# Collection stage of a GNN kernel: node numbers as rows turned by TensorE, three sum banks, list work moved

## The chip, the core and the metric

The kernel runs on one core of a Trainium2 chip. The metric is the device time of one execution in microseconds (us). Each time is the median of several runs; one further execution is recorded by the hardware profiler, and all rows below come from that one.

The engines are named as in the profile: PE is TensorE's matmuls and PEld its weight loads, DVE is VectorE, ACT is ScalarE, POOL is GpSimd, SP is SyncE (here it only issues DMAs). A trailing q (SPq, ACTq) marks an engine's sequencer, which issues DMAs and loads registers.

## The reference

A graph of 6250 nodes and 100000 edges, features 128 wide. The edges come sorted by their receiving node. A first layer sums the edge features by receiving node and runs an MLP on the sums, and then two attention layers follow (four heads of 32):

```python
recv_agg  = segment_sum(edge_attr_128, dst, 6250)          # 100000 x 128 -> 6250 x 128
collected = concat([recv_agg, x, broadcast(u)])            # 128 + 128 + 16
x = layernorm(x + (relu(collected @ W1 + b1) @ W2 + b2))
h = relu(tconv(x, src, dst, edge_weight, ...))             # softmax over the edges of each node
x = layernorm(x + relu(tconv(h, src, dst, edge_weight, ...)))
```

The change touches only how `recv_agg` is made, and the small preparations for the attention layers that run beside it.

## The kernel before

The program is a sequence of stages with a barrier of all engines between them: a table stage (0 to 38 us), the collection (`collect_stage`, to some 327 us), the update (MLP, layer norm and projections), and the two attention layers with a projection between them. Only `collect_stage` is changed.

The collection works in **bodies** of 384 consecutive edges (`BE`, three tiles of 128). A window is 32 consecutive nodes (`WN`); the sums of all windows stay in SBUF (`agg_all`). A body adds its edges to one window and the two behind it at most; which edges start a body, and which window it adds to, stands in a list made by the table stage. There are 43 **rounds** of eight bodies (`NS`), 344 bodies in all. A round has two **halves** of four bodies (`PART`). What each engine does for a body k:

- SP waits until the body of the round before has left slot k of an SBUF ring (`summed`) and issues the load of 384 x 128 floats, 192 KB, into it (L357).
- ACT issues the load of the 384 receiving-node numbers of the body, as 128 partitions of 12 bytes (L392). At the first body of a half it waits for `away_there`, which says that VectorE has read the numbers loaded into the same buffer two halves before.
- DVE, once per half, makes the one-hot weights of the next half (`mark`, called in `step` behind the first add of a half): it waits for the four loads (`node_in`), subtracts the window's first node (L438, `away_there`) and compares with 0 to 31 (L441, `hot`).
- PE waits for the one-hot weights, for a free PSUM bank (`added`), and for the rows (`rows_in`), and runs three matmuls of 128 x 32 weights by 128 x 128 rows in fp32, two passes each (L488, `summed`). Banks go round by `k % DEEP`, with `DEEP = 4`, so a body waits for the add of the body four before it.
- DVE adds the bank to the window's place in `agg_all` (L450, `added`). The windows of neighbouring bodies overlap, so each add also waits for the one before.

The order of the work on an engine is the order of the code. `rounds` runs an engine's loop, with tasks put in ahead of given rounds (its argument `between`). At the start of a round an engine loads the list values that it needs (`listed_bodies`, L221).

Beside the sums, the stage prepares lists for the attention layers, a chain that passes from engine to engine. PE computes places (`move`, ahead of round 0) that ACT copies out (`take_moves`, 1) and POOL gathers by; PE transposes the gathered fields (`turn`, 8), ACT copies them (`take_fields`, 9), PE finds the ends of runs (`find_ends`, 11), ACT copies these (`take_ends`, 12), POOL computes rows of -1 and large negative numbers from them (`cut_row` and others, L334 to L345), PE transposes the spots (`turn_spots`, 16), and ACT copies them (`take_spots`, 17). SP fills a table in DRAM (`fill`, 3), and stores the finished lists into it (`store_lists`, 21: one store at L366 and nine at L372). DVE scales attention weights and sums them per head (`shape_weights`, 14, L464 to L469).

Of the kernel before, what the change touches and what calls it, by code (L numbers as in the profile page):

```python
# [9 lines left out]
ALU = mybir.AluOpType  # L10
ACT = mybir.ActivationFunctionType
AX = mybir.AxisListType

P = 128
NODES, EDGES, FEAT, HEADS = 6250, 100000, 128, 4
HC = FEAT // HEADS
# [7 lines left out]
SCALE = float(HC) ** -0.5  # L24
# [5 lines left out]
NWIN = NW * GW  # L30
BT = 3
BE = BT * P
EP = TABLE * P
NS = 8
# [10 lines left out]
G = 32  # L45
# [6 lines left out]
KEPT = 100  # L52
FIELDS = 3

QW = FEAT + HEADS
# [137 lines left out]
def last_round(eng, m):  # L193

    return eng.value_load(m["atab"][0:1, 1, NWIN:NWIN + 1], min_val=NWIN // NS - 1, max_val=CHUNK // NS - 1)
# [32 lines left out]
def collect_stage(nc, m):  # L228
# [1 line left out]
    bank, agg_all, ident, ones, after, tile_marks, wall, ball, web, wins = (m[k] for k in (  # L230
        "bank", "agg_all", "ident", "ones", "after", "tile_marks", "wall", "ball", "web", "wins"))

    DEEP, PART, SHARE = 4, NS // 2, (KEPT + NWIN) // 2
    FIRST = 4
    PUT = 2 * P + 2
    with ExitStack() as c, ExitStack() as inner:
        def sb(name, shape, dt=F32):
            return c.enter_context(nc.sbuf_tensor(f"c_{name}", shape, dt))
# [3 lines left out]
        def sem(name):  # L242
# [5 lines left out]
        records = spare[:, 0:TCAP // G * FIELDS * G].bitcast(I32).rearrange("p (g x) -> p g x", x=FIELDS * G)  # L248
# [7 lines left out]
            m["skip"][0:1, got_at + n * TCAP:got_at + (n + 1) * TCAP] for n in range(4))  # L256
        filled = m["wide"][0:TCAP // G, NWIN * FEAT + CHUNK // 2:NWIN * FEAT + CHUNK // 2 + CHAIN]

        node = sb("node", [P, 2, PART, BT])
        away_of = sb("away_of", [P, 2, PART, BT])  # L260

        edge_no = sb("edge_no", [P, CH])
# [7 lines left out]
        rows_in = [sem(f"rows_in{k}") for k in range(NS)]  # L270
        node_in = [sem(f"node_in{g}") for g in (0, 1)]
        fetched, codes_out = sem("fetched"), [sem(f"codes_out{g}") for g in (0, 1)]
        (away_there, hot, summed, added, cleared, coded, moves_ps, taken, turned, fielded, ends_ps, ends, cut, shaped,
         filled_out, lists_out, spotted, spots_ps) = (sem(n) for n in (
            "away_there", "hot", "summed", "added", "cleared", "coded", "moves_ps", "taken", "turned", "fielded", "ends_ps",
            "ends", "cut", "shaped", "filled_out", "lists_out", "spotted", "spots_ps"))
        block = inner.enter_context(nc.Block())

        def sum_bank(k):
            return bank[k % DEEP]  # L280

        def field(t, x):
            return got[:, t, :].rearrange("p (e k) -> p e k", k=FIELDS)[:, :, x:x + 1].rearrange("p e k -> p (e k)")
# [2 lines left out]
        def _(pool):  # L286
            n = [0]

            def step(ins):

                n[0] += 1
                ins.then_inc(coded, 1)
                pool.wait_ge(coded, n[0])

            def codes(t):
                node_of, out = field(t, 2), put[:, t % 2, :]
# [47 lines left out]
            step(pool.tensor_copy(last_row[:, TCAP - 1:TCAP], apart[:, TCAP - 1:TCAP]))  # L344
            step(pool.tensor_tensor(last_row[:, 0:TCAP - 1], apart[:, 0:TCAP - 1], cut_row[:, 1:TCAP], ALU.add))  # L345
            pool.sem_inc(cut, 1)
            for g in (0, 1):
                pool.wait_ge(codes_out[g], 32 * ((CH + 1 - g) // 2))

        @block.sync  # L350
        def _(sp):
            def begin(at, more):
                at.edges = listed_bodies(nc, m, sp, at.r, 0, EP - BE)

            def step(at, k, left):
                sp.wait_ge(summed, at.body(k + 1))
                sp.dma_start(ring[:, k, :, :], m["edge_attr"][bass.ds(at.edges[k], BE), :].rearrange(  # L357
                    "(p t) f -> p t f", t=BT)).then_inc(rows_in[k], 16)

            def fill():  # L360
                sp.wait_ge(filled_out, 1)
                sp.dma_start(m["chain"], filled).then_inc(filled_out, 16)

            def store_lists():
                sp.wait_ge(fielded, 6)
                sp.dma_start(m["trec"], records).then_inc(lists_out, 16)  # L366
                sp.wait_ge(filled_out, 17)
                sp.wait_ge(cut, 1)
                table = m["chain"].rearrange("(a g) x -> a g x", a=1)

                def store(row, at):
                    sp.dma_start(table[:, :, at:at + G], row.rearrange("a (g t) -> a g t", t=G)).then_inc(lists_out, 16)  # L372

                for h in range(HEADS):
                    store(first_row, h * (G + 1) + 1)
                    store(last_row, (HEADS + h) * (G + 1))
                store(cut_row, 2 * HEADS * (G + 1))

            rounds(sp, m, step, begin, last_round, ((3, fill), (21, store_lists)))
            sp.wait_ge(lists_out, 16 * (2 + 2 * HEADS))  # L380

        @block.scalar
        def _(act):
# [3 lines left out]
            def step(at, k, left):  # L387
                g, b = k // PART, k % PART
                if b == 0:

                    act.wait_ge(away_there, at.value(2, g + 1))
                act.dma_start(node[:, g, b, :], m["drec"][bass.ds(at.edges[k], BE)].rearrange("(p t) -> p t", t=BT)  # L392
                              ).then_inc(node_in[g], 16)

            def row_parts(row):
# [25 lines left out]
            def take_spots():  # L421
                act.wait_ge(spots_ps, 1)
                for b, groups in ((0, FIRST * P // G), (1, (TCAP - FIRST * P) // G)):
# [2 lines left out]
                                   ).then_inc(fielded, 1)  # L426

            rounds(act, m, step, begin, last_round,
                   ((1, take_moves), (9, take_fields), (12, take_ends), (17, take_spots)))

        @block.vector
        def _(dve):
            def mark(at, h):

                g, bodies = h % 2, slice(h % 2 * PART, (h % 2 + 1) * PART)
                windows_of = m["wlist"][:, bass.ds(at.body(h * PART), PART)]
                dve.wait_ge(node_in[g], at.value(16 * PART, 16 * PART * (1 + h // 2)))
                dve.scalar_tensor_tensor(away_of[:, g, :, :], repeat(windows_of.unsqueeze(2), 2, BT), -float(WN),  # L438
                                         node[:, g, :, :], ALU.mult, ALU.add).then_inc(away_there, 1)
                dve.wait_ge(away_there, at.value(2, h + 3))  # L440
                dve.tensor_tensor(onehot[:, bodies, :, :].rearrange("p b t n -> p (b t) n"),  # L441
                                  repeat(m["iota_n"][:, 0:WN].unsqueeze(1), 1, PART * BT),
                                  repeat(away_of[:, g, :, :].rearrange("p b t -> p (b t)").unsqueeze(2), 2, WN),
                                  ALU.is_equal).then_inc(hot, 1)

            def add(at, k):
                dve.wait_ge(summed, at.body(k + 1 + NS))
                dve.wait_ge(added, at.body(k + NS))
                here = merged(agg_all[0:BT * WN, bass.ds(at.windows[k], 1), :])
                dve.tensor_tensor(here, here, sum_bank(k)[0:BT * WN, 0:FEAT], ALU.add).then_inc(added, 1)  # L450

            def begin(at, more):
                at.windows = listed_bodies(nc, m, dve, at.r, 1, NWIN - 1)

            def step(at, k, left):
                add(at, k)
                if k % PART == 0 and left >= PART:
                    mark(at, k // PART + 1)

            def shape_weights():  # L460
                dve.wait_ge(m["loaded"], 16 * 10)
                both = [(w, of) for w in (0, 1) for of in (wall[w], ball[w])]
                for n, (w, of) in enumerate(both):
                    dve.tensor_scalar(of[:, 0:FEAT], of[:, 0:FEAT], SCALE, None, ALU.mult).then_inc(shaped, 1)  # L464
                for n, (w, of) in enumerate(both):
                    dve.wait_ge(shaped, 4 if n < 2 else 2 + 2 * n)
                    dve.tensor_tensor(mixed[n % 2][:, :], of[:, 0:FEAT], web[w][:, :], ALU.mult).then_inc(shaped, 1)
                    dve.wait_ge(shaped, 5 + 2 * n)
                    dve.tensor_reduce(of[:, FEAT:QW], mixed[n % 2][:, :].rearrange("p (h c) -> p h c", h=HEADS), AX.X, ALU.add  # L469
                                      ).then_inc(shaped, 1)  # L470

            dve.sem_inc(added, NS)
            dve.sem_inc(away_there, 2)
            dve.memset(agg_all[:, SHARE:NWIN, :], 0.0).then_inc(cleared, 1)
            mark(Round(dve, dve.snap(last_round(dve, m) * 0)), 0)
            dve.wait_ge(cleared, 2)
            rounds(dve, m, step, begin, last_round, ((14, shape_weights),))
            dve.wait_ge(shaped, 12)

        @block.tensor  # L480
        def _(pe):
            def step(at, k, left):
                pe.wait_ge(hot, at.value(2, k // PART + 1))
                pe.wait_ge(added, at.body(k + 1 + NS - DEEP))
                pe.wait_ge(rows_in[k], at.turns(16, k))

                for t in range(BT):
                    last = pe.matmul(sum_bank(k)[t * WN:(t + 1) * WN, 0:FEAT], onehot[:, k, t, :], ring[:, k, t, :],  # L488
                                     start=True, stop=True, tile_position=(0, t * WN))
                last.then_inc(summed, 1)  # L490
# [36 lines left out]
                last.then_inc(spots_ps, 1)  # L527

            pe.sem_inc(summed, NS)
            rounds(pe, m, step, None, last_round, ((0, move), (8, turn), (11, find_ends), (16, turn_spots)))  # L530

        inner.close()
        nc.clear_and_free_semaphores(sems)
# [1579 lines left out]
```

## Time and profile before

| What | us |
|---|---|
| median of three runs | 3131.45 (3130.98 to 3133.41) |
| the profiled execution | 3133.3, span 3130.8 |
| first add of the collection starts | 46.4 |
| last add of the collection starts | 325.9 |

The page of the profile gives busy shares over the whole span, and the collection is only its first tenth, so the page says little on it: the first four of the forty equal slices hold it. What is read instead are views of this stretch: busy time by windows, and timelines of single engines, in which a row joins neighbouring instructions of one kind (x24 at L488 is four bodies: three matmuls in two passes each).

### The profile page before, as it was taken

How to read it: one execution, taken by the hardware profiler on the slowest of the kernel's cores; microseconds unless marked ns; L12 is line 12 of the kernel's file. 1: busy time of each engine (PE TensorE's matmuls, PEld its weight loads, DVE VectorE, ACT ScalarE, POOL GpSimd, SP SyncE). 2: the span in 40 equal slices, each digit the busy share in tenths (PEclk: the TensorE clock that was granted, in tenths of full speed). 3: DMA queues.
4: the chain of work that ended last, by engine and by line, in shares of the span. 5: the costliest groups of instructions: out<-in, count | busy, mean ns of one | idle time of the engine just before them, and what ended most of it. 6: DMA issues, size and time to landing. Idle time of an engine off the chain costs nothing. (4 is left out here: it accounts for less than half of the span.)

```text
span 3130.8 us, 65560 instructions
## 1 busy us (share of the span) xinstructions
PE 2128.5 (68%) x14712; PEld 1739.5 (56%) x14713; DVE 1981.0 (63%) x5172; ACT 1169.5 (37%) x3603; POOL 1925.3 (61%) x2138
## 2 busy tenths in 40 slices
PE   5566899974777777667667565566666666666750
PEld 3334799963666666555555443455555555555550
DVE  5555222234777777777777564577777777777767
ACT  1000355541444444444444432244444444434443
POOL 3600122237777777777777356777777777777726
PEclk6655899985666666666666576566666666666655
DMA  7789211124444444444444513444444444444442
GB/s 214 221 256 270 96 37 38 37 67 133 126 132 132 125 132 132 131 131 131 133 131 119 50 43 100 132 131 132 132 132 129 127 132 124 131 130 131 116 39 82
DMA packets 274897, 384.84 MB, mean 123 GB/s; under 512 B 120652, under 2 KB 206620, under 8 KB 274524
## 3 DMA queue, kind: packets, MB, share of 16 engines
q0 software_dynamic: 80768, 220.05, 25.1%
q1 hardware_dynamic: 144476, 163.04, 16.5%
q10 hardware_dynamic: 49536, 0.55, 0.9%
q14 instruction: 87, 0.71, 0.1%
q8 instruction: 30, 0.49, 0.1%
HBM read 360.42 MB, written 23.02 MB: 122 GB/s over the span
## 5 line engine op out<-in xcount | busy, mean ns | idle before, releaser
L1353 POOL DMA_INDIRECT wide<-kv,a_source x1664 | 1628.2, 978 | 513.3 <-issue 479.3
L1388 PE MATMUL psum<-wide,a_hot 128*128 128x136 f32 x3328 | 774.2, 401 | 138.3 <-DVE acc L1588 136.9
L1377 PE MATMUL psum<-wide,a_hot_t 128*128 x4992 | 648.9, 282 | 251.6 <-DVE a_product L1505 218.5
L1388 PEld LDWEIGHTS psum<-wide,a_hot 128*128 128x128 f32 x3328 | 661.5, 286 | 188.3 <-DVE acc L1588 119.7
L1377 PEld LDWEIGHTS psum<-wide,a_hot_t 128*128 128x128 bf16 x4992 | 518.2, 117 | 392.7 <-issue 309.6
L1588 DVE TENSOR_TENSOR acc<-acc,psum 128x136 f32 x1664 | 488.4, 294 | 263.7 <-issue 51.0
L1454 ACT ACTIVATE a_hot<-iota_n,a_spot 128x128 f32<-128x128 f32 x1664 | 526.6, 390 | 36.4 <-PE psum L1388 36.2
L1505 DVE TENSOR_TENSOR a_product<-psum,wide 128x512 f32<-128x512 f32 x416 | 286.9, 690 | 375.5 <-DMA wide<-kv,a_source 246.3
L1446 ACT ACTIVATE a_edge_q<-psum 128x16 f32<-128x16 f32 x416 | 76.6, 184 | 1128.5 <-PE psum L1388 1006.6
L1458 ACT ACTIVATE a_hot<-a_hot,ones 128x512 f32<-128x512 f32 x416 | 300.2, 722 | 13.6
L1508 DVE TENSOR_REDUCE a_score<-a_product 128x16 f32<-128x512 f32 x416 | 286.2, 688 | 14.2
L1565 DVE TENSOR_TENSOR wide<-wide 128x512 f32<-128x512 f32 x416 | 284.4, 684 | 0.0
L488 PE MATMUL psum<-acc 128*32 128x128 f32 x2064 | 163.1, 394 | 112.6 <-DVE wide L450 92.5
L488 PEld LDWEIGHTS psum<-acc 128*32 128x32 f32 x2064 | 103.0, 151 | 172.4 <-DVE wide L450 88.2
L450 DVE TENSOR_TENSOR wide<-wide,psum 96x128 f32 x344 | 96.9, 282 | 102.7 <-PE psum L488 80.9
L1140 DVE TENSOR_TENSOR acc<-psum,acc 128x128 f32<-128x128 f32 x49 | 14.3, 292 | 225.0 <-PE psum L995 225.0
L980 PE MATMUL psum<-skip,w1x 128*128 (+1 forms) x784 | 154.4, 279 | 0.6 <-ACT acc L1041 0.5
L1106 POOL TENSOR_TENSOR acc<-acc 128x128 f32<-128x128 f32 x49 | 22.4, 456 | 211.3 <-DMA acc<-in_x 211.3
L981 PE MATMUL psum<-acc,w1a 128*128 128x128 f32 x784 | 152.1, 276 | 0.0
L1102 POOL COPY acc<-wide 128x512 f32 (+1 forms) x49 | 29.9, 611 | 172.4 <-POOLq L534 170.8
L1394 PE MATMUL psum<-ident,a_score 128*128 128x128 f32 x52 | 24.0, 462 | 157.2 <-DVE a_score L1524 156.4
L980 PEld LDWEIGHTS psum<-skip,w1x 128*128 128x128 f32 x784 | 119.6, 193 | 4.5 <-issue 4.5
(264 smaller groups left out, 2199.9 us busy)
## 6 DMA issues: line engine op xcount, KB each, us to landing
acc<-in_edge_attr SPq DMA_DIRECT2D x344, 192.0 KB, 3.4
a_place<-places SPq DMA_DIRECT2D x104, 512.0 KB, 3.8
wide<-kv,a_source POOLq DMA_INDIRECT x1664, 2.9
kv<-acc SPq DMA_DIRECT2D x49, 128.0 KB, 1.7
kv<-p_pairs SPq DMA_DIRECT2D x24, 256.0 KB, 2.1
c_node<-drec ACTq DMA_DIRECT2D x344, 1.5 KB
a_cut<-breaks SPq DMA_DIRECT2D x208, 8.1 KB
acc<-in_x SPq DMA_DIRECT2D x49, 64.0 KB, 1.8
```

The lines of the kernel that those rows point to most:

```text
L488: last = pe.matmul(sum_bank(k)[t * WN:(t + 1) * WN, 0:FEAT], onehot[:, k, t, :], ring[:, k, t, :], start=True, stop=True, tile_position=(0 ...
L980: pe.matmul(hid_out(k, j), w1x[:, j * P:(j + 1) * P], x1t[:, bass.ds(w * P, P)], start=True, stop=False)
L981: last = pe.matmul(hid_out(k, j), w1a[:, j * P:(j + 1) * P], agg_t[k], start=False, stop=True)
L1353: pool.indirect_dma_start(out=ring[:, at.b, n, :], out_offset=None, in_=kv[:, :], in_offset=bass.IndirectOffsetOnAxis(ap=source[at.b][:, n ...
L1377: last = pe.matmul(query_out(q)[:, t, :], hot_t[:, b, q * QUAD + t, :], rows, start=(s == 0), stop=(s == SPLIT - 1), skip_group_check=True)
L1388: last = pe.matmul(sum_out(q, t), hot[q % 2][:, t, :], ring[:, (at.b + back) % 2, q * QUAD + t, LEAD:KV], start=True, stop=True, skip_grou ...
L1454: away = act.activation(hot[q % 2][:, t, :], iota_n[:, :], ACT.Abs, bias=spot[b][:, q * QUAD + t:q * QUAD + t + 1])
L1458: act.activation(hot[q % 2][:, :, :].rearrange("p t e -> p (t e)"), hot[q % 2][:, :, :].rearrange("p t e -> p (t e)"), ACT.Relu, bias=ones ...
L1505: dve.tensor_tensor(product[:, :, :], query_out(q)[:, :, 0:FEAT], ring[:, at.b, here, 0:FEAT], ALU.mult).then_inc(multiplied, 1)
L1508: dve.tensor_reduce(score[at.b][:, :, here].rearrange("p h t -> p t h"), product[:, :, :].rearrange("p t (h c) -> p t h c", h=HEADS), AX.X ...
L1565: dve.tensor_tensor(values, values, repeat(here[:, :, LEAD:LEAD + HEADS].unsqueeze(3), 3, HC), ALU.mult).then_inc(weighted, 1)
L1588: dve.tensor_tensor(here, here, sum_out(q, t), ALU.add).then_inc(added, 1)
```

## The change

1. Node numbers of a body are loaded as one row of 1536 bytes into one partition (`node_row`, four partitions for the four bodies of a half). PE turns them (`turn_nodes`): three matmuls per half, whose weights are 4 x 128 numbers taken from the rows and whose moving operand is a 4 x 4 identity, into PSUM bank 7. It stands ahead of the first body of each half, for the next half, and waits for the four rows and for `away_there`. DVE's mark waits for `nodes_turned` and reads PSUM; ACT's loads wait for `nodes_turned` in place of `away_there`.
2. `DEEP` is 3. Since 8 is no multiple of 3, `since(k)` gives how many bodies ago the bank was last used: 2 for k = 0 and 1, else 3.
3. `store_lists` is gone from SP. POOL issues the same stores after its rows are done.
4. `shape_weights` is gone from DVE. POOL does it in 28 steps (the sum per head by halving), after the stores.
5. Tasks stand at other rounds: PE `turn` 8 to 5, `find_ends` 11 to 10; ACT `take_fields` 9 to 8, `take_ends` 12 to 13, `take_spots` 17 to 19.

```diff
-    DEEP, PART, SHARE = 4, NS // 2, (KEPT + NWIN) // 2
+    DEEP, PART, SHARE = 3, NS // 2, (KEPT + NWIN) // 2
...
-        node = sb("node", [P, 2, PART, BT])
+        node_row = sb("node_row", [PART, 2, BE])
...
+        def since(k):
+
+            return next(n for n in range(1, NS) if (k - n) % NS % DEEP == k % DEEP)
+
+        def node_out(g):
+            return bank[7][:, 0:BT * PART]
...
+            def shape_weights():
+                pool.wait_ge(m["loaded"], 16 * 10)
+                for w in (0, 1):
+                    for of in (wall[w], ball[w]):
+                        step(pool.tensor_scalar(of[:, 0:FEAT], of[:, 0:FEAT], SCALE, None, ALU.mult))
+                        step(pool.tensor_tensor(mixed[w][:, :], of[:, 0:FEAT], web[w][:, :], ALU.mult))
+                        halves = mixed[w][:, :].rearrange("p (h c) -> p h c", h=HEADS)
+                        for c in (HC // 2, HC // 4, HC // 8, HC // 16):
+                            step(pool.tensor_tensor(halves[:, :, 0:c], halves[:, :, 0:c], halves[:, :, c:2 * c], ALU.add))
+                        step(pool.tensor_tensor(of[:, FEAT:QW].unsqueeze(2), halves[:, :, 0:1], halves[:, :, 1:2], ALU.add))
...
             pool.sem_inc(cut, 1)
+
+            def store(row, at):
+                pool.dma_start(table[:, :, at:at + G], row.rearrange("a (g t) -> a g t", t=G)).then_inc(lists_out, 16)
+
+            table = m["chain"].rearrange("(a g) x -> a g x", a=1)
+            pool.wait_ge(filled_out, 17)
+            pool.wait_ge(cut, 1)
+            for h in range(HEADS):
+                store(first_row, h * (G + 1) + 1)
+                store(last_row, (HEADS + h) * (G + 1))
+            store(cut_row, 2 * HEADS * (G + 1))
+            pool.wait_ge(fielded, 6)
+            pool.dma_start(m["trec"], records).then_inc(lists_out, 16)
+            shape_weights()
+            pool.wait_ge(lists_out, 16 * (2 + 2 * HEADS))
...
-            rounds(sp, m, step, begin, last_round, ((3, fill), (21, store_lists)))
-            sp.wait_ge(lists_out, 16 * (2 + 2 * HEADS))
+            rounds(sp, m, step, begin, last_round, ((3, fill),))
...
-                    act.wait_ge(away_there, at.value(2, g + 1))
-                act.dma_start(node[:, g, b, :], m["drec"][bass.ds(at.edges[k], BE)].rearrange("(p t) -> p t", t=BT)
+                    act.wait_ge(nodes_turned, at.value(2, g + 1))
+                act.dma_start(node_row[b:b + 1, g, :], m["drec"][bass.ds(at.edges[k], BE)].rearrange("(a e) -> a e", a=1)
                               ).then_inc(node_in[g], 16)
...
-                   ((1, take_moves), (9, take_fields), (12, take_ends), (17, take_spots)))
+                   ((1, take_moves), (8, take_fields), (13, take_ends), (19, take_spots)))
...
-                dve.wait_ge(node_in[g], at.value(16 * PART, 16 * PART * (1 + h // 2)))
+                dve.wait_ge(nodes_turned, at.value(2, h + 3))
                 dve.scalar_tensor_tensor(away_of[:, g, :, :], repeat(windows_of.unsqueeze(2), 2, BT), -float(WN),
-                                         node[:, g, :, :], ALU.mult, ALU.add).then_inc(away_there, 1)
+                                         node_out(g).rearrange("p (t b) -> p b t", b=PART), ALU.mult, ALU.add
+                                         ).then_inc(away_there, 1)
...
-            rounds(dve, m, step, begin, last_round, ((14, shape_weights),))
-            dve.wait_ge(shaped, 12)
+            rounds(dve, m, step, begin, last_round)
...
+            def turn_nodes(at, h):
+
+                g = h % 2
+                pe.wait_ge(node_in[g], at.value(16 * PART, 16 * PART * (1 + h // 2)))
+                pe.wait_ge(away_there, at.value(2, h + 2))
+                rows = node_row[:, g, :].rearrange("b (p t) -> b t p", t=BT)
+                for t in range(BT):
+                    last = pe.matmul(node_out(g)[:, t * PART:(t + 1) * PART], rows[:, t, :], ident[0:PART, 0:PART],
+                                     start=True, stop=True, skip_group_check=True)
+                last.then_inc(nodes_turned, 1)
+
             def step(at, k, left):
+                if k % PART == 0 and left >= PART:
+                    turn_nodes(at, k // PART + 1)
                 pe.wait_ge(hot, at.value(2, k // PART + 1))
-                pe.wait_ge(added, at.body(k + 1 + NS - DEEP))
+                pe.wait_ge(added, at.body(k + 1 + NS - since(k)))
...
             pe.sem_inc(summed, NS)
-            rounds(pe, m, step, None, last_round, ((0, move), (8, turn), (11, find_ends), (16, turn_spots)))
+            pe.sem_inc(nodes_turned, 2)
+            turn_nodes(Round(pe, pe.snap(last_round(pe, m) * 0)), 0)
+            rounds(pe, m, step, None, last_round, ((0, move), (5, turn), (10, find_ends), (16, turn_spots)))
```

## Rows read from the trace of the kernel before

**Rows 1.** Instructions of line 450: duration in ns (min/median/max), first and last start

```profile
L450 DVE TENSOR_TENSOR wide<-wide,psum x344: 271/284/285, 46.4 to 325.9; 96x128 f32 x172
```

**Rows 2.** Windows: stretch, us, busy PE PEld DVE ACT POOL (instructions), PEclk, DMA, GB/s

```profile
46.40:326.00 279.60, 171.42 (x2104) 109.44 (x2098) 156.49 (x526) 4.64 (x10) 59.81 (x75) 0.58 0.87 250
209.90:315.30 105.40, 69.58 (x876) 43.17 (x876) 62.50 (x216) 0.00 (x0) 0.00 (x0) 0.58 0.95 273
```

**Rows 3.** Timeline of DVE, 226 to 234.5 us: start, us, what, idle before and its end

```profile
227.44 0.28 DVE L450 TENSOR_TENSOR wide<-wide,psum 96x128 f32 x1 [1.14 <-PE psum L488]
...
233.17 0.28 DVE L450 TENSOR_TENSOR wide<-wide,psum 96x128 f32 x1 [1.13 <-PE psum L488]
```

**Rows 4.** Timeline of PE, 218 to 226 us

```profile
219.65 1.08 PE L488 MATMUL psum<-acc 128*32 128x128 f32 x12 [0.72 <-DVE wide L450]
...
222.98 1.93 PE L488 MATMUL psum<-acc 128*32 128x128 f32 x24 [0.61 <-DVE wide L450]
```

**Rows 5.** Timeline of PE, 92 to 120 us, with two tasks

```profile
91.84 1.93 PE L488 MATMUL psum<-acc 128*32 128x128 f32 x24 [1.11 <-DVE wide L450]
93.69 3.26 PE L509 MATMUL psum<-ident,skip 128*128 128x128 f32 x14
96.88 1.47 PE L488 MATMUL psum<-acc 128*32 128x128 f32 x24
...
114.08 5.13 PE L517 MATMUL psum<-ident,skip 128*1 128x128 f32 x27
```

**Rows 6.** Timeline of PE behind the collection, 326 to 334 us

```profile
327.15 3.54 PE L958 MATMUL psum<-u_c,w1u 16*128 16x1 f32 x16 [1.95 <-PEq L534]
```

**Rows 7.** Timeline of PE, 155.0 to 158.8 us, around the third task

```profile
154.74 1.47 PE L488 MATMUL psum<-acc 128*32 128x128 f32 x21
156.14 1.76 PE L526 MATMUL psum<-ident,skip 128*128 128x128 f32 x7
157.83 1.29 PE L488 MATMUL psum<-acc 128*32 128x128 f32 x15
```

**Rows 8.** Timeline of SP, 182 to 196 us

```profile
183.34 8.86 SPq L372 DMA_DIRECT2D chain<-skip  x9
```

**Rows 9.** Timeline of DVE, 182 to 200 us

```profile
190.30 0.17 DVE L438 SCALAR_TENSOR_TENSOR c_away_of<-wide,c_node 128x12 f32<-128x12 f32 x1 [3.41 <-DMA c_node<-drec]
...
196.91 0.28 DVE L450 TENSOR_TENSOR wide<-wide,psum 96x128 f32 x1 [4.67 <-PE psum L488]
```

**Rows 10.** Timeline of DVE, 137 to 149 us

```profile
141.89 0.28 DVE L450 TENSOR_TENSOR wide<-wide,psum 96x128 f32 x1 [0.21 <-PE psum L488]
...
143.81 0.28 DVE L467 TENSOR_TENSOR c_mixed<-wall,web 128x128 f32<-128x128 f32 x1
...
144.33 2.01 DVE L467 TENSOR_TENSOR c_mixed<-ball,web 128x128 f32<-128x128 f32 x1
...
147.49 0.28 DVE L450 TENSOR_TENSOR wide<-wide,psum 96x128 f32 x1 [0.83 <-issue]
```

**Rows 11.** Timeline of POOL, 130 to 150 us

```profile
129.21 0.80 POOL L303 TENSOR_TENSOR c_away<-c_away 128x127 f32<-128x127 f32 x1
```

**Rows 12.** Instructions of line 392, and who waited for them (us, times)

```profile
L392 ACTq DMA_DIRECT2D c_node<-drec x344: 339/339/1099, 39.4 to 317.4; - x172
...
  DVE c_away_of L438: 18.3, 22
```

**Rows 13.** Instructions of line 1313, an attention layer's row load of 1584 bytes

```profile
L1313 SPq DMA_DIRECT2D a_link<-chain x52: 233/234/347, 694.8 to 2942.5; - x52
```

**Rows 14.** DMA queues from 209.9 to 315.3 us: packets, MB, share of 16 engines

```profile
q1 hardware_dynamic: 20900, 28.55, 84.2%
q10 hardware_dynamic: 20573, 0.23, 10.9%
```

**Rows 15.** Timeline of ACT, 92 to 160 us

```profile
158.88 1.34 ACTq L392 DMA_DIRECT2D c_node<-drec  x3
```

**Rows 16.** DMA issues (page, part 6): count, KB each, us to landing

```profile
acc<-in_edge_attr SPq DMA_DIRECT2D x344, 192.0 KB, 3.4
```

More of the change, by code:

```diff
@@ L272, in collect_stage @@
         fetched, codes_out = sem("fetched"), [sem(f"codes_out{g}") for g in (0, 1)]
-        (away_there, hot, summed, added, cleared, coded, moves_ps, taken, turned, fielded, ends_ps, ends, cut, shaped,
+        (nodes_turned, away_there, hot, summed, added, cleared, coded, moves_ps, taken, turned, fielded, ends_ps, ends, cut,
          filled_out, lists_out, spotted, spots_ps) = (sem(n) for n in (
-            "away_there", "hot", "summed", "added", "cleared", "coded", "moves_ps", "taken", "turned", "fielded", "ends_ps",
-            "ends", "cut", "shaped", "filled_out", "lists_out", "spotted", "spots_ps"))
+            "nodes_turned", "away_there", "hot", "summed", "added", "cleared", "coded", "moves_ps", "taken", "turned", "fielded", "ends_ps",
+            "ends", "cut", "filled_out", "lists_out", "spotted", "spots_ps"))
         block = inner.enter_context(nc.Block())
@@ L362, in fill @@
                 sp.dma_start(m["chain"], filled).then_inc(filled_out, 16)
[L364 to L377, printed above, removed]
-            rounds(sp, m, step, begin, last_round, ((3, fill), (21, store_lists)))
-            sp.wait_ge(lists_out, 16 * (2 + 2 * HEADS))
+            rounds(sp, m, step, begin, last_round, ((3, fill),))
         @block.scalar
@@ L458, in step @@
                     mark(at, k // PART + 1)
[L460 to L470, printed above, removed]
             dve.sem_inc(added, NS)
```

## The prediction

> **What bounds the kernel now.** Only the collection changes, so I read its stretch alone: first the view by windows, then VectorE's timeline (DVE), then TensorE's (PE), then the groups that waited. The first add of the collection starts at 46.4 us and the last at 325.9 [rows 1]: 279.5 us for 43 rounds of eight bodies, 6.50 a round. The windows show the DMA engines 87% busy and the granted clock at 0.58 over the whole, and in the stretch from 209.9 to 315.3, where no task falls in, PE at 69.6 us of 105.4 and DVE at 62.5 [rows 2]: 18 rounds of 5.86, and nothing is full. In VectorE's timeline one round, from the add at 227.44 to that at 233.17, takes 5.73; of it 1.41 (1.13 of idle and the 0.28 of the add before) passes at the round's end, where VectorE's sequencer loads list values [rows 3]. So in quiet rounds VectorE's chain of adds, two marks and one list load is the bound (5.73 of 5.86). The rest of the 6.50 is lost in a few places: the list stores on SP, the weights on VectorE, PE's tasks, and waits for node numbers.
>
> **TensorE now.** Two bodies take 1.08 us and four 1.93 [rows 4]: a further body costs (1.93 - 1.08) / 2 = 0.425, two passes of 0.213. A round is 8 x 0.425 = 3.40, far under 5.73. This is the lower of the clock's two levels, 1.2 GHz (0.58 is near one half of 2.4): behind the fourteen dense passes at 93.69, four bodies take 1.47 [rows 5].
>
> **The turns (added, on PE).** Each half of a round gets three matmuls of 4 x 128 weights against 4 columns, in fp32 two passes each: six weight loads. No row has this shape. The 16-row weights with one column at 327.15 take 3.54 / 16 = 0.22 a pass [rows 6], as much as the body's pass, so few rows and columns save nothing: 6 x 0.213 = 1.28. The edges come from tasks between bodies. The seven passes at 156.14 stand between a body that ends at 154.74 + 1.47 = 156.21 and one that starts at 157.83 [rows 7]: 1.62, less one pass 1.41. The fourteen at 93.69 stand between 91.84 + 1.93 = 93.77 and 96.88: 3.11, less eight passes 1.41 [rows 5]. A body alone lasts 0.65 (1.08 - 0.425) against its pitch of 0.425, so the end that I measured from can lie 0.22 behind the point at which the next body would have begun: at most 1.63. Between 1.41 and 1.63 I take the middle, 1.52. At the higher clock I take 0.85, an estimate (six passes at half of 0.213, and the edges at up to 0.22).
>
> **The sum.** A round on PE becomes 3.40 + 2 x 1.52 = 6.44, over VectorE's 5.73. TensorE becomes the bound, and its terms alone make the time; what VectorE and SP lose today no longer counts, as long as it fits into 0.7 us a round.
> - First add: one turn more stands in the start chain, 46.4 + 0.8 = 47.2 (estimate: a turn less what the faster loading of rows gives back; -0.5 to +1.6).
> - 343 bodies x 0.425 = 145.8. 84 turns x 1.52 = 127.7.
> - PE's tasks stay, at other rounds: 3.3 and 5.1 [rows 5], 1.8 [rows 7], together 10.2.
> - Behind the tasks the clock is higher for a while. I take four rounds that then go at VectorE's 5.73: 4 x 0.7 = -2.8 (0 to -6).
> - Heavier DMA and POOL traffic at odd places: +1 (0 to +4).
>
> Sum 281.9, last add at 329.1 instead of 325.9: +3.2. Stages behind it don't change. The profiled execution took 3133.3, so 3136.5; it lay 1.85 above the median of 3131.45, so about 3135.
>
> **What the other edits bring.** All of these lie on VectorE, SP, ACT or POOL, beside a PE that is now the bound; without that cover they are gains, which the second case below needs.
> - Stores leave SP: nine of them held SP for 8.86 us [rows 8], and VectorE waited 3.41 and 4.67 behind that [rows 9]; worth up to 8.1. On POOL ten issues delay nothing that others wait for before the last wait of the stage.
> - Weights leave VectorE: between the adds at 141.89 and 147.49 lie 5.60 [rows 10], 4.2 more than a round's end needs. On POOL 28 steps at up to 0.80 (the 128 x 127 product) [rows 11] are some 22 us, ended long before 325. They may hold VectorE: while POOL worked, one product there took 2.01 against 0.28 [rows 10]. At one lock of 0.3 to 1.7 in each of up to eight marks this costs 2 to 8 us without cover, 0 with it.
> - Node numbers as rows: today VectorE waits for them 18.3 us, in 22 places; an issue takes 339 ns [rows 12]. A row of similar size elsewhere is issued in 233 ns [rows 13], and the 12-byte packets held 10.9% of the DMA engines [rows 14], which comes free. VectorE's mark then waits for a turn that stood a whole half earlier: nothing.
> - PE now waits at each half's head for the rows and for the mark of that half. Behind that wait stand all bodies of the half. The mark is done early; the rows are the third rival.
> - Three banks instead of four: a body waits for the add three bodies earlier, two at k = 0 and 1. In front of k = 0 stands a turn, and for k = 1 the add it needs is 1.5 us old. Nothing at the lower clock; VectorE's bound hides it at the higher one (0 to +0.2 a round).
> - List pieces at other rounds: ACT's tasks find their PE work done two or three rounds before, where it now sat in wait of PE with node loads queued behind. Cover as above; some 3 us without it.
>
> **Rivals.**
> 1. *The turn is hidden, VectorE stays the bound* (faster). If the busier PE is granted the higher clock, a round on PE is 8 x 0.21 + 2 x 0.85 = 3.4 (the body too at half its price). Then 42 rounds x 5.73 + 4.3 = 245, and of the losses there remain PE's tasks (about 8) and POOL's locks (4): 257, last add at 304, -22: 3110. For it: the clock did rise behind dense passes [rows 5]. Against it: 0.58 with PE busy two thirds of the quiet stretch [rows 2], the turns stream four columns only, and the sixteen passes at 327.15 kept the slow pitch [rows 6].
> 2. *Loads slip under the matmuls before them.* Then a turn has no edges, 1.28: 84 x 0.24 = -20, 3115. The rows speak against it: at both edges of the two tasks weights of the next shape came late, 1.41 where six passes are 1.28, if not more [rows 5, 7].
> 3. *The chain of node rows becomes the bound* (slower). The rows of a half are asked for only when the turn two halves before is done. Four issues at some 0.45 (three took 1.34 [rows 15]) 1.8, landing, and the next turn 1.52 must fit into 6.44: from a landing of 3.1 us on this chain decides. The nearest row, the 192 KB transfers in the same stretch, lands in 3.4 [rows 16]; with 0.50 an issue that is 6.9 a round, 43 x 0.45 = +19: 3154. Against it: a single packet should land sooner than 384 rows, and today's chain, with 128 small packets a load, fits into 5.86 in most rounds [rows 2, 12].
> 4. *It does little*: the turn costs 1.45 or so and the time stays within 4 us of 3131.
>
> The Trainium skill, in "TensorE: Matmul & The Clock Gate", section "Architectural detail: the array is 16× 32×32, not 1× 128×128", says that TensorE's queue can pull weight loads ahead of matmuls still under way. By that rule the second rival is what happens, and the sum would be 3115; the traced edges show no such gain, so it gets a small chance.
>
> **Chances.** Forecast 0.47, own range 3126 to 3145 (the turn at 1.41 to 1.63 is 18.5 us wide); first rival 0.20, second 0.06, third 0.19, fourth 0.08. A difference under 0.2% (6.3 us) can't be told from none here. A turn of 1.55 is enough for slower: 84 x 0.03 = 2.7. So of the forecast's 0.47 some 0.17 is slower, 0.27 the same, 0.03 faster. Faster: 0.20 + 0.06 + 0.03 + 0.02 = 0.31. Same: 0.27 + 0.05 = 0.32. Slower: 0.17 + 0.19 + 0.01 = 0.37. The range from 3109 to 3154 leaves out the far halves of the first and the third rival, about 2 in 10.
>
> **What would show it.** PE without idle time through the rounds, VectorE's adds waiting for PE more than the 0.2 they show now, rounds of 6.4, and a start of the body behind a turn 1.5 us late: the forecast. Rounds of 5.7, PE idle ahead of bodies for VectorE, clock above 0.7: first rival. PE idle ahead of a turn, put down to the node row's DMA: third. SP without an 8.9 us stretch of stores and VectorE without the 5.6 us at round 14 should be seen in any case. The forecast is wrong if a turn costs under 1.3 or rounds hold less than 6.2 us.

## The result

The changed kernel takes 3144.32 us (median of six runs, 3141.80 to 3148.23) against 3133.05 (six runs, 3130.98 to 3137.43): a ratio of 1.0037, 95% interval 1.0024 to 1.0049. That is 11.3 us slower, where about 3.6 were forecast. TensorE is the bound as forecast, with rounds of 6.45: 43 of them are 277.4 of the 290.1 us between the first add and the last, and the rest lies in single places. The profiled execution took 3148.23, the slowest of the six; its span is 3146.5.

The adds of the collection, which answer to [rows 1]: the last one starts at 337.8 in place of 325.9, 11.9 later. The spans of the two profiled executions differ by 15.7 (3146.5 - 3130.8): 11.9 of it are there at the last add, the other 3.8 lie behind it, where nothing was edited.

```profile
L468 DVE TENSOR_TENSOR wide<-wide,psum x344: 271/284/285, 47.7 to 337.8; 96x128 f32 x172
```

The windows over the collection and over its quiet part, to [rows 2]; columns as there:

```profile
46.40:338.10 291.70, 283.91 (x2620) 222.40 (x2619) 152.44 (x514) 5.59 (x13) 74.07 (x113) 0.52 0.78 240
210.00:320.00 110.00, 110.00 (x1023) 88.20 (x1022) 58.35 (x205) 0.00 (x0) 0.00 (x0) 0.50 0.80 246
```

In the quiet part TensorE is busy for 110.00 of 110.00 us, at the lower clock throughout (0.50, where 0.58 stood), and the DMA engines fell from 0.95 to 0.80: the bound has moved. VectorE's timeline shows a round from the add at 240.27 to that at 246.73, 6.46 us, with idle time for PE in each half, where [rows 3] had 5.73:

```profile
240.27 0.28 DVE L468 TENSOR_TENSOR wide<-wide,psum 96x128 f32 x1 [0.96 <-PE psum L506]
...
243.59 0.28 DVE L468 TENSOR_TENSOR wide<-wide,psum 96x128 f32 x1 [1.15 <-PE psum L506]
...
246.73 0.28 DVE L468 TENSOR_TENSOR wide<-wide,psum 96x128 f32 x1 [0.96 <-PE psum L506]
```

TensorE's timeline there: four bodies, a turn, four bodies, and no idle time between them. A half is 245.91 - 242.69 = 3.22; less four bodies of 0.427 each ((1.93 - 0.65) / 3, from groups of four bodies and of one), a turn costs 1.51. Of this, 1.37 pass from the turn's start to that of the next body (244.54 to 245.91), 0.23 for each of the six passes.

```profile
242.69 1.93 PE L506 MATMUL psum<-acc 128*32 128x128 f32 x24
244.54 1.44 PE L494 MATMUL psum<-ident,c_node_row 4*128 4x4 f32 x6
245.91 1.93 PE L506 MATMUL psum<-acc 128*32 128x128 f32 x24
```

The weight loads of the same turn wait 0.38 before the first, with nothing that the profile shows in their way:

```profile
244.54 1.35 PEld L494 LDWEIGHTS psum<-ident,c_node_row 4*128 4x128 f32 x6 [0.38 <-issue]
```

Now the places that cost more than a round's 6.45. At the start the first turn behind a body waits for its rows:

```profile
46.81 1.93 PE L506 MATMUL psum<-acc 128*32 128x128 f32 x24
50.61 1.44 PE L494 MATMUL psum<-ident,c_node_row 4*128 4x4 f32 x6 [1.87 <-DMA c_node_row<-drec]
51.98 1.93 PE L506 MATMUL psum<-acc 128*32 128x128 f32 x24
```

The first task (round 5) makes a half of 84.40 - 77.98 = 6.42, 3.2 too long, and nothing is faster behind it:

```profile
77.98 1.93 PE L506 MATMUL psum<-acc 128*32 128x128 f32 x24
79.84 3.25 PE L527 MATMUL psum<-ident,skip 128*128 128x128 f32 x14
83.03 1.44 PE L494 MATMUL psum<-ident,c_node_row 4*128 4x4 f32 x6
84.40 1.93 PE L506 MATMUL psum<-acc 128*32 128x128 f32 x24
```

The second (round 10) does bring the higher clock for a while (the granted clock reads 1.00 from 120 to 124 us and 0.50 again from 126): the half from 120.89 to 123.38 takes 2.49, and a turn's passes take 1.20 in place of 1.44.

```profile
115.15 4.67 PE L535 MATMUL psum<-ident,skip 128*1 128x128 f32 x28
119.75 1.21 PE L494 MATMUL psum<-ident,c_node_row 4*128 4x4 f32 x6
120.89 0.86 PE L506 MATMUL psum<-acc 128*32 128x128 f32 x18
121.90 0.42 PE L506 MATMUL psum<-acc 128*32 128x128 f32 x6 [0.15 <-DVE wide L468]
122.25 1.20 PE L494 MATMUL psum<-ident,c_node_row 4*128 4x4 f32 x6
123.38 0.85 PE L506 MATMUL psum<-acc 128*32 128x128 f32 x18
```

While GpSimd works on its long rows (130.06 to 153.31 us, rounds 12 to 14), six of VectorE's compares in a row take 1.04 to 1.86 in place of 0.56, and the next one, at 153.25, takes 0.56 again. TensorE waits for the add behind them. The kernel before has these rows too (132.41 to 156.28); there one compare took 2.32. Two of GpSimd's instructions, two of the compares, and TensorE's waits:

```profile
130.06 2.07 POOL L353 TENSOR_TENSOR skip<-skip 1x895 f32<-1x895 f32 x1
151.55 1.76 POOL L363 TENSOR_TENSOR skip<-c_apart,skip 1x895 f32<-1x895 f32 x1
```

```profile
130.69 1.86 DVE L459 TENSOR_TENSOR acc<-iota_n,c_away_of 128x384 f32<-128x384 f32 x1
142.26 1.78 DVE L459 TENSOR_TENSOR acc<-iota_n,c_away_of 128x384 f32<-128x384 f32 x1
```

```profile
133.37 1.50 PE L506 MATMUL psum<-acc 128*32 128x128 f32 x18 [0.62 <-DVE wide L468]
135.11 0.65 PE L506 MATMUL psum<-acc 128*32 128x128 f32 x6 [0.23 <-DVE wide L468]
```

In round 18 two bodies wait for their own edge rows:

```profile
177.28 0.65 PE L506 MATMUL psum<-acc 128*32 128x128 f32 x6 [1.03 <-DMA acc<-in_edge_attr]
179.13 0.65 PE L506 MATMUL psum<-acc 128*32 128x128 f32 x6 [1.21 <-DMA acc<-in_edge_attr]
```

The DMA view from 172 to 182 us suggests why: GpSimd's store of the 1344 KB list (q0) holds 39.2% of the DMA engines, and the edge rows land in 5.1 us there, against 3.1 over all of this kernel (3.4 before [rows 16]). The run with the list in pieces, below, tests it.

```profile
q0 software_dynamic: 144, 1.38, 39.2%
...
acc<-in_edge_attr SPq DMA_DIRECT2D x9, 192.0 KB, 5.1
trec<-acc POOLq DMA_DIRECT2D x1, 1344.0 KB, 7.2
```

And the parts that went as planned. In the quiet part the node queue's share is 0.8% in place of 10.9% [rows 14], the nine small stores that held SP for 8.86 [rows 8] are issued by GpSimd with no load behind them, and ACT finds the work of its tasks done (released by nothing later than its own issue):

```profile
q10 hardware_dynamic: 273, 0.21, 0.8%
```

```profile
154.00 4.59 POOL L367 DMA_DIRECT2D chain<-skip  x9 [0.69 <-POOLq L364]
```

```profile
92.59 1.85 ACT L428 ACTIVATE acc<-psum 128x512 int32<-128x512 f32 x4 [45.24 <-issue]
```

### The profile page after: what moved, and what is told of

It is laid out like the page before. It is cut to its first block and busy times, and to the rows that moved or that the text cites. A ratio compares the mean times of both kernels' runs of the same rounds, so it can differ in the third digit from the quotient of the medians.

```text
span 3146.5 us, 66695 instructions
## 1 busy us (share of the span) xinstructions
PE 2203.0 (70%) x15228; PEld 1819.5 (58%) x15229; DVE 1973.9 (63%) x5160; ACT 1169.5 (37%) x3603; POOL 1943.9 (62%) x2176
## 3 DMA queue, kind: packets, MB, share of 16 engines
q14 instruction: 138, 1.13, 0.1%
## 5 line engine op out<-in xcount | busy, mean ns | idle before, releaser
L1408 PE MATMUL psum<-wide,a_hot 128*128 128x136 f32 x3328 | 755.3, 393 | 140.7 <-DVE acc L1608 138.7
L1397 PE MATMUL psum<-wide,a_hot_t 128*128 x4992 | 634.7, 278 | 255.6 <-DVE a_product L1525 226.0
L1408 PEld LDWEIGHTS psum<-wide,a_hot 128*128 128x128 f32 x3328 | 642.7, 278 | 191.3 <-DVE acc L1608 116.5
L1397 PEld LDWEIGHTS psum<-wide,a_hot_t 128*128 128x128 bf16 x4992 | 507.8, 116 | 391.6 <-issue 310.9
L1160 DVE TENSOR_TENSOR acc<-psum,acc 128x128 f32<-128x128 f32 x49 | 14.3, 292 | 224.3 <-PE psum L1015 224.3
L494 PEld LDWEIGHTS psum<-ident,c_node_row 4*128 4x128 f32 x516 | 115.3, 314 | 41.8 <-issue 34.9
L494 PE MATMUL psum<-ident,c_node_row 4*128 4x4 f32 x516 | 122.8, 351 | 9.2 <-DMA c_node_row<-drec 8.9
```

Of the source, the lines that this page charges most:

```text
L494: last = pe.matmul(node_out(g)[:, t * PART:(t + 1) * PART], rows[:, t, :], ident[0:PART, 0:PART], start=True, stop=True, skip_group_check= ...
L1397: last = pe.matmul(query_out(q)[:, t, :], hot_t[:, b, q * QUAD + t, :], rows, start=(s == 0), stop=(s == SPLIT - 1), skip_group_check=True)
L1408: last = pe.matmul(sum_out(q, t), hot[q % 2][:, t, :], ring[:, (at.b + back) % 2, q * QUAD + t, LEAD:KV], start=True, stop=True, skip_grou ...
```

## The experiments

The last add is the sharper measure here, because the stages behind the collection, which no run edits, differ from one kernel to the next: from the last add to the end of the span they take 2801.3 us (four passes) to 2815.6 (no turn) in the profiled executions. Ratios are to the kernel before, run again beside each kernel on the same chip (medians 3133.05 to 3134.62).

| kernel | last add | median | ratio (95% interval) |
|---|---|---|---|
| before | 325.9 | 3133.05 | 1 |
| changed | 337.8 | 3144.32 | 1.0037 (1.0024 to 1.0049) |
| four passes | 312.0 | 3118.06 | 0.9952 (0.9938 to 0.9965) |
| no turn | 312.6 | 3129.72 | 0.9987 (0.9978 to 0.9996) |
| turn alone | 353.0 | 3157.00 | 1.0073 (1.0059 to 1.0087) |
| wide stream | 352.0 | 3157.93 | 1.0073 (1.0059 to 1.0087) |
| three passes | 314.0 | 3121.39 | 0.9959 (0.9945 to 0.9973) |
| four passes, four banks | 310.7 | 3117.30 | 0.9941 (0.9927 to 0.9955) |
| four passes, list in pieces | 308.4 | 3119.34 | 0.9950 (0.9935 to 0.9964) |
| three passes, list in pieces | 310.5 | 3121.84 | 0.9963 (0.9949 to 0.9978) |
| dense passes added | 376.3 | 3182.15 | 1.0149 (1.0134 to 1.0165) |
| four passes, four banks, pieces | 307.1 | 3116.74 | 0.9949 (0.9935 to 0.9962) |

**Four passes a turn.**

```diff
                 for t in range(BT):
-                    last = pe.matmul(node_out(g)[:, t * PART:(t + 1) * PART], rows[:, t, :], ident[0:PART, 0:PART], ...)
+                    turned_out = node_out(g)[:, t * PART:(t + 1) * PART]
+                    if t == 0:
+                        last = pe.matmul(turned_out, rows[:, t, :], ident[0:PART, 0:PART], ...)
+                    else:
+                        last = pe.transpose(turned_out, rows[:, t, :], ident[0:PART, 0:PART])
```

> The changed kernel, but of the three matmuls of a turn the second and third are transposing ones, which take one pass each: four weight loads a turn in place of six. Theory P (PE is the bound because of the turns): a turn costs 1.52 - 2 x 0.213 = 1.10, a round on PE 3.42 + 2.20 = 5.61, so VectorE's 5.73 takes over; the last add comes some 25 to 30 us earlier, 3113 to 3122. Theory D (the loss comes from three banks, POOL's work or the moved pieces): no change, 3140 to 3148. If PE stayed the bound in spite of fewer passes (the edges alone make the price): 3130 to 3140.

3118.06, the last add at 312.0. Theory P holds, and D falls: two passes in each turn were worth more than the whole loss. A half without waits on TensorE, in this kernel's timeline (L496 is the plain matmul, L499 the transposing two):

```profile
245.47 0.59 PE L496 MATMUL psum<-ident,c_node_row 4*128 4x4 f32 x2
245.92 0.35 PE L499 MATMUL psum<-ident,c_node_row 4*128 4x4 f32 x2
246.20 1.93 PE L510 MATMUL psum<-acc 128*32 128x128 f32 x24
248.06 0.58 PE L496 MATMUL psum<-ident,c_node_row 4*128 4x4 f32 x2
```

From 245.47 to 248.06 are 2.59: a turn of 0.88, where I expected 1.10. The two plain passes take 0.45, the two transposing ones 0.28 (245.92 to 246.20), 0.14 each, where I had 0.21 for any pass. Two halves are 5.18, under VectorE's 5.7, so VectorE bounds again: from 215 to 300 us it runs 177 instructions, twelve to a round, so a round takes 5.76 (159 and 6.42 in the changed kernel).

**No turn, all other edits kept.** Node numbers by partition as before, VectorE waits for the loads:

```diff
-                    act.wait_ge(nodes_turned, at.value(2, g + 1))
-                act.dma_start(node_row[b:b + 1, g, :], ...rearrange("(a e) -> a e", a=1)
+                    act.wait_ge(away_there, at.value(2, g + 1))
+                act.dma_start(node[:, g, b, :], ...rearrange("(p t) -> p t", t=BT)
...
-                if k % PART == 0 and left >= PART:
-                    turn_nodes(at, k // PART + 1)
```

> The changed kernel without the turn: node numbers are loaded by partition as before the change, VectorE waits for these loads, and three banks, POOL's stores and weights and the moved pieces stay. Theory P: rounds fall back to 5.7 to 5.9 and the other edits show what they are worth: 8.1 (stores) + 4.2 (weights) + 3 (moved pieces) less some 5 of POOL's locks, so 3120 to 3128 against 3133 before the change. Theory D: still above the kernel before, 3138 or more.

The last add is at 312.6: the other edits are worth 13.3 us, against 10 expected. That is as early as with four passes a turn (312.0), and the quiet rounds are as long (175 instructions of VectorE from 215 to 300 us, 5.83 a round; before, 174 and 5.86). So the cheaper turn gains next to nothing over having none: it only stops costing, and 13.3 of the 13.9 us that the four-pass kernel gains on the collection come from the other edits.

The median is 4.9 below that of the kernel before in the same session (3134.62), less than the collection gives. The difference lies behind the collection: from the last add to the end of the span are 3128.2 - 312.6 = 2815.6 us, before 3130.8 - 325.9 = 2804.9. The attention layers' gathers on GpSimd took 1638.8 us here against 1628.2, about as much more. The groups of the two pages, before first:

```profile
L1353 POOL DMA_INDIRECT wide<-kv,a_source x1664 | 1628.2, 978 | 513.3 <-issue 479.3
```

```profile
L1354 POOL DMA_INDIRECT wide<-kv,a_source x1664 | 1638.8, 985 | 512.8 <-issue 474.7
```

Why these 1664 gathers take 0.7% longer was not tested; no edit touches them. Behind the last add the profiled executions of this kernel and of the four-pass one differ by 14.3 us, 13.7 of it in the gathers (1638.8 against 1625.1); so the 11.7 us between their medians come from there and not from the collection.

**The turn alone**, on the kernel before, with three banks (the diff is the change without its `store`, `shape_weights` and round numbers).

> The kernel before with the turn, the row loads and three banks alone; stores stay on SP, weights on VectorE, the pieces at their old rounds. Theory P: rounds of 6.45, and of the stalls at the stores and the weights what 0.7 us a round does not cover comes on top: 3144 to 3152, not faster than the changed kernel. Theory D: about 3133 or less.

3157.00, above what theory P had said, the last add at 353.0. So the other edits save 15.2 us under the turn (353.0 - 337.8), about as much as without it (13.3). My "0.7 us a round covers" was wrong: each stall reaches TensorE. It waits 5.96 us behind the weights on VectorE (at 157.51), and 10.0 us in five places for node rows, 1.7 to 1.9 of it behind each of the three tasks. SP's stores stop the edge loads for 9.01 us, the ring runs empty, TensorE waits 5.12 for rows and VectorE 7.92:

```profile
198.48 9.01 SPq L379 DMA_DIRECT2D chain<-skip  x9
```

```profile
211.35 1.32 PE L509 MATMUL psum<-acc 128*32 128x128 f32 x12 [5.12 <-DMA acc<-in_edge_attr]
```

```profile
212.25 0.28 DVE L458 TENSOR_TENSOR wide<-wide,psum 96x128 f32 x1 [7.92 <-PE psum L509]
```

**A wide stream in the turn.**

```diff
-            return bank[7][:, 0:BT * PART]
+            return bank[7][:, 0:BT * P].rearrange("p (t x) -> p t x", x=P)[:, :, 0:PART]
...
-                    last = pe.matmul(node_out(g)[:, t * PART:(t + 1) * PART], rows[:, t, :], ident[0:PART, 0:PART], ...)
+                    last = pe.matmul(bank[7][:, t * P:(t + 1) * P], rows[:, t, :], ident[0:PART, :], ...)
```

> The changed kernel with the same six passes a turn, but the moving operand of each is the identity's first four rows at their full 128 columns, so that a pass streams 128 columns in place of 4 (124 of them zero and not used). Theory P alone: a pass still takes 0.213, so a turn stays at 1.52 or grows by up to 0.1, and the time stays at 3144 to 3153. Rival C (the lower clock is what makes a pass 0.213, and the clock follows what TensorE streams): the granted clock of the collection rises from 0.52 to 0.8 or more, rounds fall to 5.7, and the time to 3112 to 3122.

The granted clock stayed at 0.50 in the quiet part, so rival C falls. The time, 3157.93, lies above the 3144 to 3153 expected: a half is 247.62 - 244.18 = 3.44, a turn 1.73, 0.22 more than with four columns, twice what I allowed.

```profile
244.18 1.93 PE L506 MATMUL psum<-acc 128*32 128x128 f32 x24
246.04 1.65 PE L494 MATMUL psum<-ident,c_node_row 4*128 4x128 f32 x6
```

```profile
210.00:320.00 110.00, 110.00 (x966) 82.81 (x966) 54.74 (x192) 0.00 (x0) 0.00 (x0) 0.50 0.76 231
```

**Dense passes added to the turn.**

```diff
                 for t in range(BT):
+                    for n in range(4 if t == 1 else 0):
+                        pe.transpose(bank[7][:, P:2 * P], ident[:, :], ident[:, :])
```

> The changed kernel with four dense transposing passes of the 128 x 128 identity added to every turn (their output is not used). First rival's condition: if dense passes bring the higher clock and keep it, a turn's ten passes and four bodies take some 2.5 us a half, VectorE's 5.7 a round is the bound, and the time is 3112 to 3125 in spite of the added work. If the clock stays at the lower level: 4 x 0.213 x 84 = +72, 3210 to 3225. In between if the clock swings.

3182.15, in between: the clock swings. One stretch stands at the lower level, the next at the higher. With twelve VectorE instructions a round, the first holds 72 / 12 = 6 rounds of 8.7 us, the second 60 / 12 = 5 rounds of 6.4:

```profile
210.00:262.00 52.00, 52.00 (x409) 40.11 (x408) 20.32 (x72) 0.00 (x0) 0.00 (x0) 0.50 0.60 181
268.00:300.00 32.00, 30.10 (x339) 23.10 (x336) 17.11 (x60) 0.00 (x0) 0.00 (x0) 1.00 0.78 238
```

A half at the higher level takes 3.2 us, not the 2.5 that I expected. So the first rival's condition can be brought about, but by four dense passes a half that cost more than the clock gives back: the last add is at 376.3, against 337.8 without them.

**Three passes a turn.** All three are transposing; the turn stands behind the last body of the half before, its waits ahead of that body.

```diff
-                if k % PART == 0 and left >= PART:
-                    turn_nodes(at, k // PART + 1)
+                turning = k % PART == PART - 1 and left == NS
+                if turning:
+                    await_nodes(at, k // PART + 2)
...
                 last.then_inc(summed, 1)
+                if turning:
+                    turn_nodes(at, k // PART + 2)
```

> All three matmuls of a turn are transposing ones, three weight loads. For that the turn stands behind the last body of the half before (the same order of work), and its waits stand before that body, 0.4 us earlier. With four passes a half without waits took 2.59 us on PE, so the bound is VectorE's 5.7 a round already. Theory P: nothing more is to be had, 3114 to 3121. If PE is still the bound in part of the rounds (a third of e1's halves have VectorE waiting for PE): up to 8 us less, 3108 to 3114. If the earlier wait for the rows binds: above 3121.

3121.39, the last add at 314.0, two later than with four passes. TensorE is busy for 72.44 of the 85 us from 215 to 300, against 80.06 with four passes, and the rounds are no shorter (175 instructions of VectorE): taking a pass out gains nothing more. The third expectation, that the earlier wait binds, isn't ruled out for the two us: TensorE waits 8.1 us for node rows here, against 4.7 with four passes.

**Four banks again.**

```diff
-    DEEP, PART, SHARE = 3, NS // 2, (KEPT + NWIN) // 2
+    DEEP, PART, SHARE = 4, NS // 2, (KEPT + NWIN) // 2
...
-            return bank[7][:, 0:BT * PART]
+            return bank[0][:, 2 * FEAT:2 * FEAT + BT * PART]
```

> The four-pass kernel with four sum banks again (the turned numbers go to unused columns of bank 0). The prediction held three banks at 0 to 0.2 us a round. Theory: no change, 3114 to 3121. Rival: with three banks TensorE can't run far enough ahead of VectorE's mark, and the fourth gives back 0.1 to 0.4 a round, 4 to 17 us: 3100 to 3113.

3117.30, the last add at 310.7 against 312.0, the first at 46.8 against 47.7: from first to last 0.4 us less. So three banks cost no more than that with VectorE as the bound; with six passes a turn, four banks were not run.

**The list in four pieces.**

```diff
-            pool.dma_start(m["trec"], records).then_inc(lists_out, 16)
-            shape_weights()
+            for part in range(PIECES):
+                here = slice(part * TCAP // G // PIECES, (part + 1) * TCAP // G // PIECES)
+                pool.wait_ge(lists_out, 16 * (1 + 2 * HEADS + part))
+                pool.dma_start(m["trec"][:, here, :], records[:, here, :]).then_inc(lists_out, 16)
+                shape_weights(part)
```

> The four-pass kernel, but GpSimd stores the 1.3 MB list in four pieces, each behind the one before and with a quarter of the weights between them. Theory: the 4.5 us that round 18 loses, where row loads take up to 7.8 us to land, come from that store, and in pieces they shrink to 1 to 2: the last add 2 to 4 us earlier. Rival: the bytes have to go through the same DMA engines, which are nearly full, so the loss only spreads: last add within 1 us of 312.0.

The last add is at 308.4, 3.6 earlier. Of this, 1.2 is there at the first add already (46.5 against 47.7), long before the store; from first to last 2.4 us are saved, as the first theory has it. TensorE's waits for edge rows between 150 and 195 us fall from 4.7 to 1.2. The times don't show it (3119.34): so little is within what the stages behind differ by.

**Three passes and pieces, and four passes with four banks and pieces.**

> Three passes a turn and the list in four pieces. If both add up, it is the fastest here: the last add at 304 to 310 and 3106 to 3116. If three passes bring nothing and the store's loss only spreads, 3114 to 3121.

> The four-pass kernel with four sum banks and the list in four pieces: the last add at 306 to 309 (310.7 less the 3 us of round 18, or as e7's 308.4), the time 3112 to 3119. Faster than the kernel before by 0.4 to 0.7%.

The first missed its ranges (310.5, 3121.84), as three passes alone did by a little; from first to last add the pieces save 2.8 us there. The second has the earliest last add (307.1) and 3116.74, as expected; there the pieces save 3.4 from first to last. The four-pass versions can't be told from each other by their times; each beats the kernel before by about 0.5%.

## Why the prediction was right, and where not

- **The bound and the turn: right.** Predicted 1.52 a turn and rounds of 6.44; measured 1.51 to 1.52 and 6.45. Taking the turn out (or two passes of it) takes the loss away, the turn alone makes it. The turn goes together with the row loads in all runs, so that the two are not told apart. That 1.52 was met to 0.01 is in part luck: it is the middle taken between two readings, and its parts were others: 1.37 for the six passes and 0.14 ahead of them, where I had 1.28 and 0.24.
- **The term that was too small: "heavier traffic at odd places, +1".** It measured 8 us, outside its own band of 0 to 4: the first wait for rows 1.9, VectorE held by GpSimd's rows in rounds 12 to 14 some 3, the list store in round 18 some 3. The last add came at 337.8 in place of the 329.1 of the sum; these make 7 of the 8.7 us. The other terms were within 0.7: first add 47.7 (47.2), bodies at 0.427, the three tasks with the faster stretches behind two of them 6.9 (10.2 - 2.8 = 7.4). Another 0.9 lies in the last two halves, which have no turn between them and go at VectorE's pace. The loss was three times the forecast one; 3144.32 still lies inside the stated 3126 to 3145 because that range had been made wide for the turn, which came out in its middle. This too is luck.
- **The cover: wrong.** Where I wrote that 0.7 us a round covers the stalls on VectorE and SP, I treated a bound as slack. TensorE full all the time means that each wait that reaches it adds to the end; only the buffers between (eight ring slots, three banks) cover, and 9 us of stores are longer than these. The turn alone shows it: 15.2 us. The values that I gave without cover (8.1 + 4.2 + 3, less 2 to 8 of locks: 7.3 to 13.3) reach the 13.3 of the kernel without a turn only at their upper end. The weights on GpSimd, for which I had set the locks aside, hardly held VectorE in the changed kernel: one compare took 0.64 (at 173.18), the others 0.56. It was while GpSimd worked on its long rows that VectorE was held. What each of these edits is worth by itself was not run.
- **First rival** (higher clock): it did not come in the quiet part (0.50). Behind the second task, where it did, a turn takes 1.13 from its start to the next body's (122.25 to 123.38), in place of 1.37; my 0.85 was too low. **Second** (loads slip under the matmuls): no; 0.38 of idle time stands ahead of the loads of a turn, and a turn costs 1.51, not 1.28. **Third** (node rows): in the changed kernel only once in earnest, 1.87 us at the start; with the turn alone, 10.0 us.
- **The chances**: the forecast time lay within 0.2% of the time before, the measured one at 0.37%. The forecast's sign and mechanism held; "slower" had 0.37.

## What to carry to other kernels

Before giving a small job to an engine that seems idle, count its passes at the clock that the profile grants and add its two edges: here 84 turns of 1.5 us on an engine 66% busy made it the bound, and a cheaper form of the same job (a transposing pass) turned a loss of 0.4% into a gain of 0.5%. Compare also with not moving the job at all: without any turn the collection ended as early (312.6 against 312.0), so the gain was that of the other edits. An engine that becomes the bound has no slack to hide stalls in; only the buffers ahead of it hide them. One edit can hide what the others are worth: run it alone, and run the others without it.

## What the runs showed of the hardware

- A transposing pass of 4 x 128 weights and 4 columns took 0.14 us, a plain fp32 matmul pass of the same shape 0.23, at the lower clock.
- Streaming 128 columns through four rows in place of four columns cost 0.22 us more a turn and left the granted clock at 0.50; four dense 128 x 128 passes a turn brought stretches at 1.00. In the changed kernel the clock stood at 0.50 with TensorE busy for 110.00 of 110.00 us.
- One 1344 KB store from GpSimd came with a landing of the edge rows of 5.1 us, against 3.1 over all; stored in four pieces, it saved 2.4 to 3.4 us from first add to last.
- While GpSimd worked on rows of 1 x 896 (rounds 12 to 14 of the changed kernel), a compare of 128 x 384 on VectorE took 1.04 to 1.86 us in place of 0.56.
